# Time mix: numerator and denominator summed by TensorE in PSUM, scale and shift on ScalarE

## What was changed

The two additions that form the denominator and the numerator leave VectorE. TensorE does them: two matmuls by the identity accumulate in one bank, for the denominator and for the numerator, in a new piece "sums" with lag 2 at the end of its list. ScalarE takes the logarithm of the denominator from PSUM, and VectorE reads the numerator from PSUM in the product that gives y. Scale and shift of the normalised y (gain) move from VectorE to ScalarE, behind the projections and ahead of the reciprocal, which moves to the end of ScalarE's list. VectorE adds to the stream (output) before the quotient, which is now last. The two new banks are had by sharing: key and receptance use one bank, so the receptance matmul waits for the copy of the key, and both variances use one bank, with waits between them. GpSimd's list stays, and waits for the matmuls in place of the additions.

```diff
-        pcen, pvar, pk, pv, pr, pcen2, pvar2, pout = (
+        pcen, pvar, pkr, pv, pcen2, pden, pnum, pout = (
             ctx.enter_context(nc.psum_tensor(f"mix_{n}", [P, 512], F32)) for n in
-            "pcen pvar pk pv pr pcen2 pvar2 pout".split())
+            "pcen pvar pkr pv pcen2 pden pnum pout".split())
...
             def variance(p, c, ready, free):
                 ready(sq_out, c)
                 free(logv_out, c, 1)
+                pe.wait_ge(logv2_out, at(p, K, c - 3))
                 nc.tensor.matmul(pvar[:, 0:N], kit.average[:, :], sq[:, :], start=True, stop=True).then_inc(var_mm, 1)
 
             def project(p, c, ready, free):
                 ready(h_out, c)
-                for i, (bank, used, done) in enumerate(((pk, key_out, k_mm), (pv, val_out, v_mm), (pr, er_out, r_mm))):
-                    free(used, c, 1)
-                    nc.tensor.matmul(bank[:, 0:N], weights[:, i, :], h[:, :], start=True, stop=True).then_inc(done, 1)
+                free(er_out, c, 1)
+                nc.tensor.matmul(pkr[:, 0:N], weights[:, 0, :], h[:, :], start=True, stop=True).then_inc(k_mm, 1)
+                free(val_out, c, 1)
+                nc.tensor.matmul(pv[:, 0:N], weights[:, 1, :], h[:, :], start=True, stop=True).then_inc(v_mm, 1)
+                ready(key_out, c)
+                nc.tensor.matmul(pkr[:, 0:N], weights[:, 2, :], h[:, :], start=True, stop=True).then_inc(r_mm, 1)
+
+            def sums(p, c, ready, free):
+
+                ready(da_out, c)
+                ready(b1_out, c)
+                free(logden_out, c, 1)
+                nc.tensor.matmul(pden[:, 0:N], kit.ident[:, :], ex[:, c % 2, 3, :], start=True, stop=False)
+                nc.tensor.matmul(pden[:, 0:N], kit.ident[:, :], da[:, :], start=False, stop=True).then_inc(denom_mm, 1)
+                ready(nb_out, c)
+                free(y_out, c, 1)
+                nc.tensor.matmul(pnum[:, 0:N], kit.ident[:, :], nb[:, :], start=True, stop=False)
+                ready(na_out, c)
+                nc.tensor.matmul(pnum[:, 0:N], kit.ident[:, :], na[:, :], start=False, stop=True).then_inc(numer_mm, 1)
...
             def variance_y(p, c, ready, free):
                 ready(sq2_out, c)
                 free(logv2_out, c, 1)
-                nc.tensor.matmul(pvar2[:, 0:N], kit.average[:, :], sq2[:, :], start=True, stop=True).then_inc(var2_mm, 1)
+                tail = isinstance(p, int) and p == PAIRS // 2 - 1
+                pe.wait_ge(logv_out, at(p, K, min(c + 4, K) if tail else c + 4))
+                nc.tensor.matmul(pvar[:, 0:N], kit.average[:, :], sq2[:, :], start=True, stop=True).then_inc(var2_mm, 1)
 
             def output(p, c, ready, free):
                 ready(gated_out, c)
                 free(stream_out, c, 1)
                 nc.tensor.matmul(pout[:, 0:N], weights[:, 3, :], gated[:, :], start=True, stop=True).then_inc(out_mm, 1)
 
-            steps(pe, (0, center), (3, center_y), (0, variance), (3, variance_y), (0, project), (4, output))
+            steps(pe, (0, center), (3, center_y), (0, variance), (3, variance_y), (0, project), (4, output), (2, sums))
...
             def projected(p, c, ready, free):
                 ready(k_mm, c)
                 free(e1_out, c, 2)
-                nc.scalar.activation(key[:, c % 2, :], pk[:, 0:N], ACT.Copy).then_inc(key_out, 1)
+                nc.scalar.activation(key[:, c % 2, :], pkr[:, 0:N], ACT.Copy).then_inc(key_out, 1)
 
                 ready(r_mm, c)
                 free(sr_out, c, 1)
-                nc.scalar.activation(er[:, :], pr[:, 0:N], ACT.Exp, scale=-1.0).then_inc(er_out, 1)
+                nc.scalar.activation(er[:, :], pkr[:, 0:N], ACT.Exp, scale=-1.0).then_inc(er_out, 1)
                 ready(er_out, c)
                 nc.scalar.activation(er[:, :], er[:, :], ACT.Ln, bias=kit.col("one")).then_inc(ler_out, 1)
...
             def reciprocal(p, c, ready, free):
 
-                ready(denom_out, c)
-                nc.scalar.activation(denom[:, :], denom[:, :], ACT.Ln).then_inc(logden_out, 1)
+                ready(denom_mm, c)
+                free(recip_out, c, 1)
+                nc.scalar.activation(logden[:, :], pden[:, 0:N], ACT.Ln).then_inc(logden_out, 1)
                 ready(logden_out, c)
                 free(y_out, c, 1)
-                nc.scalar.activation(recip[:, :], denom[:, :], ACT.Exp, scale=-1.0).then_inc(recip_out, 1)
+                nc.scalar.activation(recip[:, :], logden[:, :], ACT.Exp, scale=-1.0).then_inc(recip_out, 1)
 
...
+            def gain(p, c, ready, free):
+                ready(yn_out, c)
+                free(gated_out, c, 1)
+                nc.scalar.activation(ya[:, :], yn[:, :], ACT.Identity, bias=kit.col("ln_b"),
+                                     scale=kit.col("ln_w")).then_inc(ya_out, 1)
+
             steps(act, (0, square), (2, output_exponentials), (3, square_y), (0, deviation), (1, state_exponentials),
-                  (3, deviation_y), (2, reciprocal), (0, projected))
+                  (3, deviation_y), (0, projected), (3, gain), (2, reciprocal))
...
-            def denominator(p, c, ready, free):
-                ready(da_out, c)
-                ready(b1_out, c)
-                free(recip_out, c, 1)
-                nc.vector.tensor_tensor(denom[:, :], da[:, :], ex[:, c % 2, 3, :], ALU.add).then_inc(denom_out, 1)
-
             def quotient(p, c, ready, free):
-                ready(na_out, c)
-                ready(nb_out, c)
-                free(y_out, c, 1)
-                nc.vector.tensor_tensor(numer[:, :], na[:, :], nb[:, :], ALU.add).then_inc(numer_out, 1)
-                ready(numer_out, c)
+                ready(numer_mm, c)
                 ready(recip_out, c)
                 free(cen2_mm, c, 2)
-                nc.vector.tensor_tensor(y[:, c % 2, :], numer[:, :], recip[:, :], ALU.mult).then_inc(y_out, 1)
+                nc.vector.tensor_tensor(y[:, c % 2, :], pnum[:, 0:N], recip[:, :], ALU.mult).then_inc(y_out, 1)
...
-            def gain(p, c, ready, free):
-                ready(yn_out, c)
-                free(gated_out, c, 1)
-                nc.vector.tensor_scalar(ya[:, :], yn[:, :], kit.col("ln_w"), kit.col("ln_b"),
-                                        ALU.mult, ALU.add).then_inc(ya_out, 1)
-
...
-            steps(dve, (1, maxima), (2, states), (0, project), (2, denominator), (3, norm_y), (3, gain), (0, value), (2, quotient),
-                  (4, output))
+            steps(dve, (1, maxima), (2, states), (0, project), (3, norm_y), (0, value), (4, output), (2, quotient))
...
-                free(numer_out, c, 1)
+                free(numer_mm, c, 1)
...
-                free(denom_out, c, 1)
+                free(denom_mm, c, 1)
```

More of the change, by code:

```diff
@@ L955, in time_mix @@
         decay, first = rates[:, 0:1], rates[:, 1:2]
-        sq, logv, rstd, h, sq2, logv2, rstd2, yn, ya, gated, er, bv, na, nb, da, best, numer, denom, recip = (
+        sq, logv, rstd, h, sq2, logv2, rstd2, yn, ya, gated, er, bv, na, nb, da, best, logden, recip = (
             sb(n, [P, N]) for n in ("sq logv rstd h sq2 logv2 rstd2 yn ya gated er bv na nb da best "
-                                    "numer denom recip").split())
+                                    "logden recip").split())
         key, val, sr, y = sb("key", [P, 2, N]), sb("val", [P, 4, N]), sb("sr", [P, 5, N]), sb("y", [P, 2, N])
@@ L962, in time_mix @@
         ex = sb("ex", [P, 2, 4, N])
-        pcen, pvar, pk, pv, pr, pcen2, pvar2, pout = (
+        pcen, pvar, pkr, pv, pcen2, pden, pnum, pout = (
             ctx.enter_context(nc.psum_tensor(f"mix_{n}", [P, 512], F32)) for n in
-            "pcen pvar pk pv pr pcen2 pvar2 pout".split())
+            "pcen pvar pkr pv pcen2 pden pnum pout".split())
         weights_in, rates_out, passed = sems("weights_in rates_out passed")
-        cen_mm, var_mm, k_mm, v_mm, r_mm, cen2_mm, var2_mm, out_mm = sems(
-            "cen_mm var_mm k_mm v_mm r_mm cen2_mm var2_mm out_mm")
+        cen_mm, var_mm, k_mm, v_mm, r_mm, cen2_mm, var2_mm, out_mm, denom_mm, numer_mm = sems(
+            "cen_mm var_mm k_mm v_mm r_mm cen2_mm var2_mm out_mm denom_mm numer_mm")
         sq_out, logv_out, rstd_out, key_out, val_out, er_out, ler_out, sr_out, a2_out, b2_out, a1_out, b1_out = sems(
@@ L973, in time_mix @@
             "h_out topc_out top_out e2_out best_out numc_out num_out denc_out den_out")
-        numer_out, denom_out, logden_out, recip_out, y_out, yn_out, stream_out = sems(
-            "numer_out denom_out logden_out recip_out y_out yn_out stream_out")
+        logden_out, recip_out, y_out, yn_out, stream_out = sems("logden_out recip_out y_out yn_out stream_out")
         d2_out, d1_out, e1_out, bv_out, na_out, nb_out, da_out, gated_out = sems(
@@ L1015, in _ @@
         def _(pe):
-            open_all(pe, cen_mm, var_mm, k_mm, v_mm, r_mm, cen2_mm, var2_mm, out_mm)
+            open_all(pe, cen_mm, var_mm, k_mm, v_mm, r_mm, cen2_mm, var2_mm, out_mm, denom_mm, numer_mm)
```

(6 more changed lines are left out.)

## What the kernel has to compute

```python
def _wkv(w, u, k, v):
    def step(carry, kv):
        p, q, o = carry
        kt, vt = kv
        no = jnp.maximum(o, u + kt)
        a = jnp.exp(o - no)
        b = jnp.exp(u + kt - no)
        y = (a * p + b * vt) / (a * q + b)
        no2 = jnp.maximum(w + o, kt)
        a2 = jnp.exp(w + o - no2)
        b2 = jnp.exp(kt - no2)
        return ((a2 * p + b2 * vt, a2 * q + b2, no2), y)
    ...
k = jnp.einsum('btc,dc->btd', x, Wk)
v = jnp.einsum('btc,dc->btd', x, Wv)
r = jnp.einsum('btc,dc->btd', x, Wr)
sr = jax.nn.sigmoid(r)
y = _wkv(spatial_decay / t, spatial_first / t, k, v)
y = _layernorm(y, ln_w, ln_b)
return jnp.einsum('btc,dc->btd', sr * y, Wo)
```

## The kernel as it stood

| | |
|---|---|
| time, median of three runs | 6774.47 us (6765.89 to 6783.81) |
| time of the profiled execution | 6760.34 us |
| its span | 6758.5 us |
| stretch 3750 to 4350 us (time mix), 600 us: TensorE busy | 385.04 us |
| VectorE busy | 551.75 us |
| ScalarE busy | 381.23 us |
| GpSimd busy | 474.61 us |
| granted TensorE clock in the stretch | 0.82 |

### Profiler output for the unedited kernel

The page is one execution under the profiler, slowest core; times in us unless marked ns, Lnnn a source line. Parts: engine busy times, 40 slices in busy tenths (PEclk is TensorE's granted clock), DMA queues, the critical chain, the costliest instruction groups (busy, mean ns, idle before and its releaser), DMA issues. The chain is left out here.

```text
span 6758.5 us, 177509 instructions
## 1 busy us (share of the span) xinstructions
PE 6100.7 (90%) x63499; PEld 3678.3 (54%) x63499; DVE 4533.3 (67%) x9011; ACT 3263.2 (48%) x6088; POOL 3047.5 (45%) x3036
## 2 busy tenths in 40 slices
PE   7699999999989999999998666669999999999998
PEld 2366666665346666666533222235566555555555
DVE  3577777775237777677523999966777766777666
ACT  5455554555755445445576666633333333333333
POOL 6533333332013333333201878745565555555556
PEclk8799999999999999999998888879999999999999
DMA  3200000000000000000000000000000000000000
GB/s 39 27 2 1 1 1 1 1 1 2 0 10 2 2 2 1 1 1 1 2 0 2 1 1 0 1 12 9 8 8 8 7 8 8 8 8 7 8 8 10
DMA packets 19814, 38.04 MB, mean 6 GB/s; under 512 B 6115, under 2 KB 11075, under 8 KB 18977
## 3 DMA queue, kind: packets, MB, share of 16 engines
q0 software_dynamic: 6336, 5.69, 1.2%
q1 hardware_dynamic: 12768, 22.48, 1.1%
HBM read 14.99 MB, written 13.16 MB: 4 GB/s over the span
## 5 line engine op out<-in xcount | busy, mean ns | idle before, releaser
L1679 POOL TENSOR_TENSOR moe_acc<-moe_acc,moe_scaled 128x512 f32<-128x512 f32 x816 | 1042.8, 1278 | 961.4 <-DVE moe_scaled L1612 928.6
L504 POOL TENSOR_TENSOR scores<-scores,rmax 128x392 f32<-128x392 f32 x768 | 649.7, 846 | 1717.5 <-DVE rmax L777 1717.5
L1502 ACT ACTIVATE moe_hidden<-moe_phid,moe_b 128x512 f32<-128x512 f32 x816 | 561.4, 688 | 1207.7 <-PE moe_phid L1402 1200.0
L669 ACT ACTIVATE pt<-pt_ps 98x512 f32<-98x512 f32 x1024 | 611.0, 597 | 1094.6 <-PE pt_ps L583 1091.7
L1413 PEld LDWEIGHTS moe_pout<-moe_w,moe_hidden 128*64 128x64 f32 x26112 | 847.5, 140 | 526.8 <-issue 322.1
L1413 PE MATMUL moe_pout<-moe_w,moe_hidden 128*64 128x64 f32 x26112 | 967.2, 228 | 28.0 <-DVE moe_hidden L1606 23.9
L1402 PE MATMUL moe_phid<-moe_h,moe_w 64*128 64x512 f32 x3264 | 933.7, 649 | 43.0 <-issue 42.1
L772 DVE TENSOR_TENSOR scores<-pscore,score_bias 128x392 f32<-128x392 f32 x1024 | 577.8, 564 | 485.2 <-PE pscore L568 476.4
L1612 DVE TENSOR_TENSOR moe_scaled<-moe_pout,moe_wt 128x512 f32<-128x512 f32 x816 | 557.0, 683 | 402.4 <-PE moe_pout L1413 402.4
L1606 DVE TENSOR_SCALAR moe_hidden<-moe_phid,moe_b 128x512 f32<-128x512 f32 x816 | 606.2, 743 | 237.0 <-PE moe_phid L1402 235.9
L596 PEld LDWEIGHTS po<-va,pt 98*64 98x64 f32 x16384 | 569.3, 139 | 189.7 <-issue 189.3
(11 more groups left out here) (217 smaller groups left out, 9635.8 us busy)
## 6 DMA issues: line engine op xcount, KB each, us to landing
fused_out<-moe_result SPq DMA_DIRECT2D x102, 126.0 KB
txt_rows<-in_tables,txt_ids POOLq DMA_INDIRECT x198, 3.3
patches<-in_patches SPq DMA_DIRECT2D x16, 196.0 KB, 3.0
score_bias<-in_amask SPq DMA_DIRECT2D x2, 784.0 KB
moe_w<-in_w SPq DMA_DIRECT2D x1, 1024.0 KB, 4.8
attn_w<-in_attn_w SPq DMA_DIRECT2D x2, 320.0 KB
moe_w<-in_w SPq DMA_DIRECT2D x1, 512.0 KB, 5.1
scores<-in_relbias SPq DMA_DIRECT2D x2, 196.0 KB
```

Source lines behind the costliest of these rows:

```text
L504: nc.gpsimd.tensor_tensor(scores[:, w % 4, :, :], scores[:, w % 4, :, :], rmax[:, w % 4, :].unsqueeze(2).broadcast_to([P, NH, WIN]), ALU.s ...
L669: nc.scalar.activation(pt[:, v % 2, :, :].rearrange("p g q -> p (g q)"), pt_ps[0:2 * WIN, :], ACT.Exp).then_inc(pt_out, 1)
L1502: nc.scalar.activation(hidden[:, e % 2, 0, :], phid[:, i % 3, 0:N], ACT.Relu, bias=b1[:, e:e + 1]).then_inc(hidden_act, 1)
L1679: nc.gpsimd.tensor_tensor(acc[:, buf, :, :], acc[:, buf, :, :], scaled[:, e % 2, :, :], ALU.add).then_inc(acc_out, 1)
```

## Forecast, written ahead of the run

VectorE was taken to bound the time mix, busy 552 of 600 us, but the new lists make it wait: 56 steps x 2.8 us = 157 us more, so 6930 us; predicted 6928 us, between 6850 and 6975.

## Timing with the edit

Slower: a run takes 2.1% more time than it did.

The kernel after takes 6920.38 us, the median of three runs (6914.44 to 6924.6), against 6774.47 us before: 1.0214 times the time, 95% interval 1.0189 to 1.0239, 146 us slower. Its profiled execution has a span of 6912.6 us.

A forecast was written before the change was run, and what follows sets the result against it.

The forecast's parts named there:

- VectorE's saved time would be lost: Time mix, behind h: three operations leave VectorE, 2.7 us per step, but what was removed becomes waiting.
- the last identity matmul would release the quotient: End of each step: four identity matmuls follow the output projection, 3.1 us, and the quotient needs the last of them.
- ScalarE's reciprocal should end ahead of the numerator: End of each step: ScalarE's reciprocal was expected to finish before TensorE's numerator; no size given.
- the four matmuls were the whole price: Behind the output projection: four identity matmuls at 0.77 us, 3.1 us; the next step starts 3.1 us later.
- The sum of 2.8 us per step: Net loss in each of 56 time-mix steps: 2.8 us, 157 us in all, giving 6930 us.
- The first term: Behind h: the next step starts at 4113.5 instead of 4110.4, 3.1 us later.
- The second, an estimate: Ahead of h: the stretch stays, perhaps 0.3 us shorter because GpSimd overlaps VectorE less.
- The clock: TensorE's projections: shorter idle might keep the high clock, returning about 1.8 us per step, 100 us, 6830 us; no separate chance.

## Looking back

### Why the prediction was right, and where its steps were off

The forecast was 6928 us, slower; 6920.38 us was measured. The main cause of the outcome: the change puts the quotient last in VectorE's list and behind two chains that both start with the projections, and VectorE can't begin the next step until it is done. VectorE's step went from 13.69 to 16.10 us, 56 x 2.41 = 135 us, and the whole time mix from 800.6 to 931.8 us, 131 us of the 146. The stages that the change does not touch differ by 23 us between the two profiled executions. In what follows "behind h" is the stretch from the start of h, the input of the projections, to VectorE's first operation of the next step, and "ahead of h" the rest of the step (means of 55 steps of one execution).

1. That VectorE's saved time would be lost was right. It fell from 552 to 339 us busy in a stretch of 600 and the kernel became slower. The three operations taken away had stood between h and the addition to the stream, while TensorE did key, value, receptance and output. The two ended almost together: VectorE waited for the output matmul in 14 of 56 steps only, and in the step that ends at 4110.43 us its quotient ended 0.12 us behind that matmul. So with less to do VectorE could gain no more than about 0.1 us there. With the gain on ScalarE and two banks shared, but the additions and both lists as before, its wait for the value matmul grew from 32.1 to 69.1 us over the 56 steps, and nothing was saved.

2. That the last identity matmul would release the quotient was right: it ended the wait in 56 of 56 steps. That this is a matter of the wait and not of the work was shown by a kernel with both lists as before that did the four matmuls at the same place in TensorE's list with nobody reading them, beside VectorE's own additions: 6836 us, against 6837 us without them.

3. "ScalarE's reciprocal should end ahead of the numerator" held, but by 0.33 us only (the median of 56 steps), and the forecast took from it that the four matmuls were the whole price. They are not. With the sums given back to VectorE and the new lists kept, the kernel took 6933 us: the reciprocal, now behind the receptance's three operations and the gain, holds the quotient by itself, which starts within 0.10 us of its end in every step. With the kernel after less two of its four identity matmuls it took 6896 us, with the reciprocal put ahead of the receptance's operations 6903 us, with both 6833 us; the step went from 16.10 to 15.97, 15.97 and 14.77 us, and its part behind h from 9.81 to 9.47, 9.72 and 8.50 us. Whoever had mended only what the waits name would have gained 0.13 us of a step. The two chains are not independent: in 30 of 56 steps ScalarE itself waited for the second matmul of the denominator before it took the logarithm, 0.4 us each.

4. The sum of 2.8 us per step was made of 3.1 us behind h less 0.3 us ahead of it; 2.41 us were measured. The first term was right: behind h the step grew from 6.60 to 9.81 us, by 3.21 us. The second, an estimate, was too small: ahead of h the step shrank from 7.09 to 6.28 us, by 0.81 us. One step shows it: 4117.69 - 4110.43 = 7.26 us before and 4117.60 - 4111.40 = 6.20 us after. The reason shows in VectorE's operation that writes best; before and after (min, median, max ns):

```profile
L1153 DVE SCALAR_TENSOR_TENSOR mix_best<-mix_key,mix_rates,mix_top x56: 697/1328/1416, 3674.6 to 4429.7; 128x459 f32<-128x459 f32 x56
```

```profile
L1178 DVE SCALAR_TENSOR_TENSOR mix_best<-mix_key,mix_rates,mix_top x56: 695/697/699, 3696.1 to 4585.7; 128x459 f32<-128x459 f32 x56
```

Before, GpSimd's product bv was already running when best began in 50 of 56 steps, and best ended 0.49 us behind it. After, bv ends while VectorE waits for the quotient (in the step that begins at 4111.40 us GpSimd did it from 4110.27 for 1.17 us, and best began at 4112.79). In the mean best went from 1.27 to 0.70 us and the top scan, for the same reason, from 1.44 to 1.21 us: together the 0.81 us. Behind h single steps differ with the clock: with key, value, receptance and output at the low one it was 4111.40 - 4100.75 = 10.65 us, in the next step, where the clock had risen by the receptance, 4126.72 - 4117.60 = 9.12 us; a step before had 6.42 us.

5. The clock was named as what could bring 100 us back, if a shorter idle ahead of the key matmul kept it high. The mean granted clock of a stretch of 600 us of the time mix went only from 0.82 to 0.83. TensorE still idles about 3 us ahead of the key matmul (4.46 us before) and projections still start 1.5 us apart in many steps; from key to output it takes 4.34 us in the mean of 52 steps, before 4.25 us.

6. The forecast gave the shared banks and the gain's place no price. With the additions and both lists as before, and only these two left of the change, the kernel took 6837 us, 0.87% above the 6785 us measured for the kernel before beside it (0.65 to 1.09%). The profile shows two candidates: the receptance matmul starts 3.38 us after the key matmul instead of 3.06 us, as it waits for the key's copy, and GpSimd waits 3.9 us per step for the gain, after which its operations lie beside VectorE's num scan, 1.87 us instead of 1.14 us. The step grew by 0.57 us ahead of h, where the num scan lies, and by 0.41 us behind h, where the projections lie; no run has the one without the other. In the kernel after neither candidate shows: ScalarE copies the key at once, the receptance matmul starts 2.86 us behind the key matmul in the mean of 52 steps (before 3.01 us), and the num scan takes 1.14 us. So these prices can't be added to the others.

### What to carry to other kernels

An operation taken from the busiest engine saves time only if it stood on the path: here VectorE's operations ran beside four matmuls that ended only 0.12 us ahead of them in the step looked at, and what replaced them was put behind those matmuls. In engines with fixed lists, follow for the last piece of a step every chain that it waits for, and note how far apart they end; the wait in the profile names the last one, and a second that ends 0.33 us earlier takes its place at once. To find such a pair, shorten each alone and both together.

### What the runs showed of the hardware

VectorE and GpSimd hold each other up, and what counts is which of the two began first. Before, GpSimd's product was already running when best, which has two inputs in SBUF, began in 50 of 56 steps: best then ended 0.49 us behind the product's end (0.48 to 0.50) and took 1.41 us in the median. In the kernel after best began first in all 56 steps, and though GpSimd's next operation began beside it, it took 0.70 us. The num scan took 1.14 us in the median where it began first (55 of 56 steps before); with the gain on ScalarE, the shared banks and the lists of before it began second in 53 of 56 steps, ended 0.97 us behind GpSimd's operation (0.96 to 0.98) and took 1.84 us in the median. An operation with one of its two inputs in PSUM was not held up: the quotient of the kernel after took 0.64 us in 49 steps in which GpSimd was running, where the quotient of before, with both inputs in SBUF, took 1.31 us or more in the three steps in which it was. The Trainium skill, "SBUF — State Buffer", section "SBUF: two separate sides", has the pair of ports that these two engines share as an exclusive lock: the one that starts first has it for its whole instruction, and the other is blocked. The durations here agree.

With the four matmuls per step removed and the additions on VectorE, TensorE waited for the quotient instead (2.38 us in one step), the granted clock of the stretch fell from 0.83 to 0.71, and the kernel took 6933 us against 6920 us. With both lists as before the four matmuls, done and read by nobody, raised it from 0.77 to 0.89, and the value matmul followed the key matmul by 1.24 us in the mean of 52 steps instead of 1.60 us; the time stayed, 6836 us against 6837 us, and the receptance matmul still waited for the key's copy.
